# Text-tree rows spread over the partitions: TensorE products in place of a store and two broadcast loads

## The edit

The store and the two broadcast loads go. TensorE multiplies the rows by a column of the identity that is repeated over 77 columns, once per image, which leaves that image's two rows on all 77 partitions of a bank; three images share a bank, five banks are used in turn. VectorE and ScalarE copy the 22 groups to `tree_bc`, even groups the one, odd groups the other: fourteen groups ahead of the first reordering of pixels, eight behind it.

```diff
--- before.py
+++ after.py
@@ -321,11 +321,8 @@
         seq_t = [carve(HALF * SW // 2, TEXT).bitcast(BF16).rearrange("p (b c) -> p b c", c=SW) for _ in range(2)]
         par_t = [carve(HALF * 78 // 2, TEXT).bitcast(BF16).rearrange("p (b c) -> p b c", c=78) for _ in range(2)]
         tree_bc = xT[0:TEXT, 0:IMAGES * TEXT].bitcast(BF16).rearrange("p (k b t) -> p k b t", k=2, t=TEXT)
-        tree_dram = nc.dram_tensor("tree_dram", (2, IMAGES, TEXT), BF16, kind="Internal").ap()
 
         tree_row = sem("tree_row")
-        tree_out = sem("tree_out")
-        tree_in = sem("tree_in")
         tree_colmm = sem("tree_colmm")
         tree_col = sem("tree_col")
         tree_start = [sem(f"tree_start{u}") for u in range(2)]
@@ -371,15 +368,51 @@
             assert n[0] == TREE_ROW, n[0]
         TREE_ROW = 21
 
-        def tree_loads(act):
-            act.wait_ge(tree_row, TREE_ROW)
-            nc.scalar.dma_start(tree_dram.rearrange("k b t -> b k t"), tree_rows_b).then_inc(tree_out, 16)
-            act.wait_ge(tree_out, 16)
-            for k in range(2):
-                src = tree_dram[k:k + 1, :, :].rearrange("k b t -> k (b t)").to_broadcast([TEXT, IMAGES * TEXT])
-                nc.scalar.dma_start(xT[0:TEXT, 0:IMAGES * TEXT].bitcast(BF16)[:, k * IMAGES * TEXT:(k + 1) * IMAGES * TEXT],
-                             src).then_inc(tree_in, 16)
-
+        PER_BC = 3
+        BC_GROUPS = -(-IMAGES // PER_BC)
+        BC_BANKS = (6, 7, 1, 2, 3)
+        BC_FIRST = 14
+        BC_DVE, BC_ACT = -(-BC_GROUPS // 2), BC_GROUPS // 2
+        bc_mm, bc_dve, bc_act = sem("bc_mm"), sem("bc_dve"), sem("bc_act")
+        tree_rows_flat = tree_rows_b.rearrange("p k t -> p (k t)")
+
+        def bc_images(k):
+            return range(PER_BC * k, min(PER_BC * k + PER_BC, IMAGES))
+
+        def bc_bank(k):
+            return bank[BC_BANKS[k % len(BC_BANKS)]][0:TEXT, 0:len(bc_images(k)) * 2 * TEXT]
+
+        def spread_rows_pe(pe):
+            for k in range(BC_GROUPS):
+                if k >= len(BC_BANKS):
+                    old = k - len(BC_BANKS)
+                    if old % 2 == 0:
+                        pe.wait_ge(bc_dve, old // 2 + 1)
+                    else:
+                        pe.wait_ge(bc_act, old // 2 + 1)
+                for n, b in enumerate(bc_images(k)):
+                    last = nc.tensor.matmul(bc_bank(k)[:, n * 2 * TEXT:(n + 1) * 2 * TEXT],
+                                            identb[0:IMAGES, b:b + 1].to_broadcast([IMAGES, TEXT]), tree_rows_flat,
+                                            start=True, stop=True)
+                last.then_inc(bc_mm, 1)
+            pe.wait_ge(bc_dve, BC_DVE)
+            pe.wait_ge(bc_act, BC_ACT)
+
+        def bc_views(k):
+            ims = bc_images(k)
+            return tree_bc[:, :, ims[0]:ims[-1] + 1, :], bc_bank(k).rearrange("p (b k t) -> p k b t", k=2, t=TEXT)
+
+        def spread_rows_dve(dve, groups):
+            for k in groups:
+                dve.wait_ge(bc_mm, k + 1)
+                dst, src = bc_views(k)
+                nc.vector.tensor_copy(dst, src).then_inc(bc_dve, 1)
+
+        def spread_rows_act(act, groups):
+            for k in groups:
+                act.wait_ge(bc_mm, k + 1)
+                dst, src = bc_views(k)
+                nc.scalar.copy(dst, src).then_inc(bc_act, 1)
         def tree_pe(pe):
             pe.wait_ge(pool_const, POOL_CONST)
             pe.wait_ge(tree_row, TREE_ROW)
@@ -388,6 +421,7 @@
                 last = nc.tensor.transpose(bank[0][0:TEXT, k * IMAGES:(k + 1) * IMAGES], tree_rows[:, k, :],
                                            ident[0:IMAGES, 0:IMAGES])
             last.then_inc(tree_colmm, 1)
+            spread_rows_pe(pe)
             pe.wait_ge(tree_col, 2)
 
             with pe.Fori(0, TURNS_1) as i:
@@ -429,9 +463,12 @@
             dve.wait_ge(tree_col, 1)
             nc.vector.tensor_copy(lr_cols, tree_cols[:, 2:4, :].rearrange("p k b -> p b k")).then_inc(tree_col, 1)
             dve.wait_ge(tree_col, 2)
-            for p in (0, 2):
-                spread_x(nc.vector, dve, 0, p)
-            dve.wait_ge(tree_in, 32)
+            spread_rows_dve(dve, range(0, BC_FIRST, 2))
+            spread_x(nc.vector, dve, 0, 0)
+            spread_rows_dve(dve, range(BC_FIRST, BC_GROUPS, 2))
+            spread_x(nc.vector, dve, 0, 2)
+            dve.wait_ge(bc_dve, BC_DVE)
+            dve.wait_ge(bc_act, BC_ACT)
 
             def turn(i, more):
                 for u in range(2):
@@ -475,8 +512,9 @@
             turn(TURNS_1 - 1, False)
 
         def tree_act(act):
-            tree_loads(act)
+            spread_rows_act(act, range(1, BC_FIRST, 2))
             spread_x(nc.scalar, act, 0, 1)
+            spread_rows_act(act, range(BC_FIRST + 1, BC_GROUPS, 2))
 
             def turn(i, more):
                 for lv in range(TREE_LEVELS - 1):
```

## What the kernel has to compute

```python
def body(carry, t):                       # one step per text position
    X, par, lr, head, tail = carry
    parent = par[bidx, head]
    x_parent = X[bidx, parent]
    x_it = jnp.concatenate([lrvec, x_parent[:, :-2]], axis=1)
    X = X.at[bidx, t].set(x_it)
    ...
X = _build_tree(tokens) * p ** jnp.arange(128)
h = jnp.concatenate([tok(X_images), X], axis=1)      # (64, 65 + 77, 128)
h = h + attention(layernorm(h))
h = h + experts(layernorm(h))
```

## Baseline

| what | before |
|---|---|
| time, median of 3 runs (lowest to highest) | 2147.52 us (2142.78 to 2154.62) |
| the profiled execution: time, span | 2150.91 us, 2149.1 us |
| busy share of the span: PE, DVE, ACT, POOL | 89%, 65%, 63%, 65% |
| share of the chain that ended last: PE, DVE, DMA | 62%, 19%, 4% |
| mean granted clock of TensorE | 0.958 |

### One profiled run, no edit

How to read it: one execution, slowest core, us unless ns; L and a number is a source line. 1 busy time by engine, 2 the same in 40 slices (tenths; PEclk the granted TensorE clock), 3 DMA queues, 4 the chain that set the end, 5 groups by cost and what they waited for, 6 DMA issues and landing times.

```text
span 2149.1 us, 67671 instructions
## 1 busy us (share of the span) xinstructions
PE 1922.7 (89%) x19065; PEld 1660.7 (77%) x19065; DVE 1402.8 (65%) x6352; ACT 1349.5 (63%) x4709; POOL 1406.3 (65%) x2164
## 2 busy tenths in 40 slices
PE   4998868999999999999878878877999999999985
PEld 3777756777777777777666666666999999999974
DVE  5777676777777777777654454544666666666655
ACT  2555357888888888888755555563555555555531
POOL 5777506777777777777656676775555655656544
PEclk7999969999999999999998998998999999999998
DMA  8899699961000000000021111111222222222258
GB/s 185 164 174 178 126 423 419 420 244 57 0 0 0 0 0 0 0 0 0 1 88 45 48 52 45 51 51 54 68 68 69 68 68 69 67 69 69 67 173 297
DMA packets 159491, 213.42 MB, mean 99 GB/s; under 512 B 28400, under 2 KB 128556, under 8 KB 149804
## 3 DMA queue, kind: packets, MB, share of 16 engines
q1 hardware_dynamic: 140166, 172.54, 27.5%
q0 software_dynamic: 18944, 38.60, 5.5%
q10 hardware_dynamic: 320, 1.54, 0.3%
HBM read 91.62 MB, written 120.98 MB: 99 GB/s over the span
## 4 chain that ended last, share of the span: by engine, by line
PE 62%; DVE 19%; issue 8%; DMA 4%; ACT 3%; POOL 2%; DVEq 1%; SPq 0%; POOLq 0%; ACTq 0%
PE bank L1664 12%; PE bank L1683 11%; PE bank L581 6%; DVE work L1110 5%; PE bank L859 4%; PE bank L877 4%; PE bank L866 4%; DVE region L1110 3%; PE bank L1362 3%; PE bank L813 3%; PE bank L1372 3%; PE bank L788 3%; DMA xT<-routed_rows 2%; PE bank L803 2%; ACT xT L1415 2%
## 5 line engine op out<-in xcount | busy, mean ns | idle before, releaser
L1743 POOL DMA_INDIRECT routed_rows<-xT x300 | 346.6, 1155 | 248.5 <-DVE xT L1730 155.5
L1693 ACT ACTIVATE xT<-bank,xT 128x128 f32<-128x128 f32 x1200 | 342.1, 368 | 258.1 <-PE bank L1664 258.1
L1706 DVE COPY xT<-region 128x1028 f32 x302 | 214.1, 709 | 222.2 <-issue 208.7
L1610 POOL DMA_INDIRECT slot_rows<-xT,work x284 | 275.4, 970 | 126.7 <-issue 81.6
L1664 PE MATMUL bank<-xT 128*128 128x128 f32 x2408 | 333.4, 282 | 0.0
L1683 PE MATMUL bank<-xT 128*128 128x128 f32 x2400 | 317.0, 275 | 0.0
L1664 PEld LDWEIGHTS bank<-xT 128*128 128x128 f32 x2408 | 293.4, 192 | 9.4
L1683 PEld LDWEIGHTS bank<-xT 128*128 128x128 f32 x2400 | 292.2, 192 | 0.0
L975 POOL TENSOR_SCALAR work<-work 128x128 f32<-128x128 f32 x512 | 179.2, 372 | 84.2 <-DVE work L1116 84.2
L975 POOL TENSOR_SCALAR region<-region,work 128x128 f32<-128x128 f32 x512 | 179.2, 372 | 78.5 <-DVE work L1116 78.5
L534 POOL COPY work<-region 32x1792 f32<-32x1792 f32 x48 | 167.4, 3488 | 66.3 <-DMA region<-in_x_dram 52.1
(11 more groups left out here) (265 smaller groups left out, 4181.8 us busy)
## 6 DMA issues: line engine op xcount, KB each, us to landing
slot_rows<-region SPq DMA_DIRECT2D x73, 1040.0 KB, 22.4
region<-in_x_dram SPq DMA_DIRECT2D x192, 196.0 KB
xT<-slot_rows SPq DMA_DIRECT2D x302, 65.0 KB
xT<-routed_rows SPq DMA_DIRECT2D x17, 1024.0 KB, 8.3
region<-in_L_ffn_re_w_dram SPq DMA_DIRECT2D x32, 256.0 KB, 5.8
routed_rows<-xT POOLq DMA_INDIRECT x300
slot_rows<-xT,work POOLq DMA_INDIRECT x284, 2.3
out_dram<-xT SPq DMA_DIRECT2D x17, 256.0 KB, 5.4
```

Of the source, the lines that this page charges most:

```text
L1610: nc.gpsimd.indirect_dma_start(slot_rows, bass.IndirectOffsetOnAxis(ap=send_to[q][:, j, k:k + 1], axis=0), send[q][:, j, k, :], None).then ...
L1693: nc.scalar.activation(act_r[u % 2][:, k, :], bank[2 + u % 2][:, k * 128:(k + 1) * 128], ACT.Gelu, bias=tile_w[u % 3][:, 2 * HIDDEN + k:2 ...
L1706: nc.vector.tensor_copy(tile_w[c % 3].unsqueeze(1), expert_w[:, bass.ds(e, 1), :]).then_inc(w_ready, 1)
L1743: nc.gpsimd.indirect_dma_start(routed_rows, bass.IndirectOffsetOnAxis(ap=y_to[u], axis=0), y_row[u], None).then_inc(y_sent[u], 16)
```

## On the chip

New time over old: 0.9968, so close to no change.

| what | after |
|---|---|
| time, median of 19 runs (lowest to highest) | 2140.26 us (2130.25 to 2147.43) |
| the kernel before beside it, 19 runs | 2147.56 us (2138.52 to 2154.62) |
| ratio, 95% interval | 0.9968, 0.9956 to 0.9979 |
| the profiled execution: time, span | 2130.25 us, 2128.5 us |
| share of the chain that ended last: PE, DVE, DMA | 49%, 21%, 6% |

The change saves about 7 us. What follows goes by stretches of the first stage.

The account below looks back on a forecast made before the run. The prediction took the embedding stage to wait on a DRAM chain, VectorE idling 11.41 us; a start 6.9 us earlier plus 0.5 to 1 us from a busy TensorE made 7.5 us, hence 2140 us, range 2132 to 2148.

Parts of the forecast that it names:

- The first turn starts 6.9 us earlier: Embedding stage: with no wait for DRAM, the turns start at about 35.2 us instead of 42.06, 6.9 us earlier.
- the 25.8 of the sum: VectorE, free at 20.05 us, was to finish its first seven evictions, partly paced by TensorE, at 25.8 us.
- An eviction takes 0.65 us: Copies of the spread rows out of PSUM: 0.65 us per 462 elements, eleven costing VectorE 7.1 us.
- The feared doubling of this cost: Evictions take twice 0.65 us, bank waits stack: first comparison about 45 us, kernel 2151 us; slower by over 0.5%: chance 0.05.
- A product takes 0.15 us: The 64 small products added on TensorE: 0.15 us each, about 10 us, under the copies.
- The second image chunk comes earlier too: First turn: the chunk, no longer sharing DMA with the broadcast, lands about 6.9 us earlier, so the gain stays.
- TensorE comes busy into the first turn: First turn: part of a slow stretch may vanish, 0.5 to 1 us more gain.
- Later turns are paced by TensorE and simply shift: Turns after the first: TensorE and its evictions pace them, so they move with the earlier start.
- the sum of 7.5 us: Whole kernel: the earlier start of 6.9 us and 0.5 to 1 us from a busy TensorE, together 7.5 us.

## Afterwards

### Why the prediction held, and where its reasons did not

The time was right: 2140 us was predicted, 2140.26 measured. The main cause of the measured 7 us is that VectorE, and with it the first of the eight turns, no longer waits for rows that came through DRAM, so that all eight turns of the first stage (text tree and patch embedding) run earlier. With VectorE held until 43.10 us in the kernel after, and no DMA traffic added, the whole gain was gone: 2150.30 us beside 2145.86 for the kernel before (ratio 1.0013, 0.9995 to 1.0031; the change itself has 0.9968 and, in a second set of runs, 0.9953). The end of the first stage came 1.5 us later than before in that trace, for a start 1.0 us later. So the 1.54 MB of DMA that the change also removes gave nothing by themselves.

What these 1.54 MB add once the wait is gone is less clear. With the traffic put back and no wait, the kernel took 2145.18 us beside 2145.86 (ratio 1.0000, 0.9981 to 1.0018), which shows no gain. Its trace ended the first stage 4.7 us earlier than before all the same, where two traces of the kernel after did so by 11.0 and 5.8 us.

Point by point:

- *The first turn starts 6.9 us earlier, VectorE being ready at 35.2 in place of 42.06 us.* The start came out near, by two misses that cancel. VectorE began the first comparison at 32.91 us, 9.2 us earlier, as its first seven evictions ended at 24.0 us and not at the 25.8 of the sum. The first tree product came only 7.2 us earlier, at 35.87 in place of 43.07 us, since TensorE was in its first patch piece until about 36 us; the sum had no such term.
- *An eviction takes 0.65 us, eleven on VectorE 7.1 us.* It held: 0.63 us on VectorE, 0.54 on ScalarE, mostly in time that was idle before. The feared doubling of this cost did not come.
- *A product takes 0.15 us, about 10 us in all.* Too high: the first fifteen took 77 ns each, at a granted clock of 1.00, and 210 like them in another kernel, back to back at the half clock, 129 ns each. Nothing hung on it, since most ran under the copies.
- *The second image chunk comes earlier too, so that the gain isn't handed back in the first turn.* Right: GpSimd found its pixels there at 36.20 us, where it had waited for them until 45.12. With the traffic put back the chunk landed at 44.5 us, and the early turn waited for it. With the wait put back instead, the chunks came early and the DMA engines then idled until the late turns freed the tiles (share 0.20 in 45 to 60 us; 0.85 and 0.61 in two traces of the kernel after).
- *TensorE comes busy into the first turn, so part of a slow stretch vanishes, 0.5 to 1 us more.* This term is not borne out. The products that spread the rows did not raise the clock: it was 0.50 from 22 to 30 us, and the first patch piece took 5.68 us (5.47 before). With spare fp32 products in the kernel before, TensorE was at its full clock in the first turn, which ended 2.4 us earlier, and nothing was left of it at the end of the stage in that trace (256.8 us, 256.4 before); the interval of its time (0.9967 to 1.0010) is too wide to exclude 1 us.
- *Later turns are paced by TensorE and simply shift.* The shift held: from the end of the first turn to the end of the stage passed 186.7 us before, and 186.1 and 186.2 us in two traces of the kernel after. That TensorE paces them is only a part of it. In one of the two traces the chain that ended last runs through TensorE, as before, and in the other through the image loads and GpSimd's reorderings, so the loads lie close behind. With 1.54 MB put between the loads of two later turns the kernel took 2153.56 us beside 2147.71, slower than the kernel before, though its first turn started as early as in the kernel after. The turns shift as long as the loads shift with them.

That the sum of 7.5 us met the medians' 7.3 so closely is in part luck. The interval of the ratio allows 4.5 to 9.4 us, the start came out by misses that cancel, one term is not borne out, and no term stood for what set the two traces of the kernel after 5 us apart in the first turn, which the last section tells.

The image loads moved with the turns. From their first issue at 7.1 us to the reordering of the last chunk they took 231 us before, and 221 and 227 us in two traces of the kernel after. They took 226 us with the traffic put back, and 233 us with only the wait put back, so their end follows the wait more than the bytes. The rest of the kernel, the same code, took from 1883.1 to 1895.4 us in the eight traces of this study, so single spans do not bear the size of the gain; the medians do.

What stays open is the share of the traffic. With it put back the kernel's time, with an interval of about 4 us to each side, shows no gain, while the end of the stage in its one trace kept 4.7 us. 2.2 us of the difference lie in setup products behind the stage, at a granted clock of 0.82; it was 1.00 there in the kernel before and in both traces of the kernel after, but 0.82 also with only the wait put back and with the traffic put in the middle. Why, no run shows.

### What to carry to other kernels

Where a stage is fed by loads that wait for tiles and by work that waits for loads, look for both before pricing an earlier start: it pays in full only if the next load comes earlier too, and freed DMA time pays only if tiles are free to take it. Ask also which engine's work ends last at the new start: here it was TensorE's first piece and no longer VectorE. And test a gain at the end of the stage, not at the end of the first turn, and in more than one trace: 2.4 us gained by a faster clock left no trace 190 us later, and two traces of one program ended the stage 5.3 us apart.

### What the runs showed of the hardware

Beside a copy of GpSimd (SBUF to SBUF, 3.4 to 3.7 us), VectorE's small operations on SBUF can take as long as the copy still runs: a copy of 77x8 bf16 took 3.38 us where it takes 0.16, a comparison of 77x308 bf16 3.69 us where it takes 0.47; the first comparison of the kernel after took 1.50 us, from 32.91 to 34.41, with GpSimd's copy running from 30.61 to 34.07. Two runs of the same program fell on different sides of this: in one the copy of eight elements ended before GpSimd's copy began at 36.20 us, in the other it came 0.3 us behind its start, and their first turns ended 5 us apart. The Trainium skill, page "SBUF — State Buffer", section "Who interferes with whom", says that VectorE and GpSimd share a pair of SBUF ports as an exclusive lock: a VectorE operation with two SBUF inputs contends for it with a GpSimd one that reads SBUF, so does one in a mode that uses both ports, and whichever starts first blocks the other until it has ended. The traces agree: each of the three delayed operations ended within 0.4 us of the end of the copy beside it. Two of them, the comparisons, have two SBUF inputs; which mode the copy of eight elements ran in, no view shows.

TensorE stayed at the 1.2 GHz level (granted clock 0.50 from 30 to 45 us) through 27.16 us of small bf16 products with no pause (64 rows by 77 columns of weights, 154 columns each). In the same place, fp32 products with 128 by 128 weights had it at 1.00 from 30 us on. In the kernel after, too, the clock fell during the small products (here with waits for banks between them), from 1.00 in 18 to 20 us to 0.50 in 22 to 30 us. So a busy TensorE isn't yet one at its full clock.
